# Moving v(tanh + 1) of a gated expert layer from two POOL operations to one DVE operation

**Profiler page.** One profiled execution on the slowest core, in us unless ns is written; L12 is line 12 of the kernel. 1 busy time (PEld: TensorE's weight loads), 2 busy tenths in 40 slices (PEclk: granted clock), 3 DMA queues, 4 the chain that ended last, 5 costly groups with the idle time before them and its releaser, 6 DMA issues.

```text
span 1505.6 us, 21304 instructions
## 1 busy us (share of the span) xinstructions
PE 1392.1 (92%) x7281; PEld 807.9 (54%) x7281; DVE 793.5 (53%) x2117; ACT 795.1 (53%) x1862; POOL 611.2 (41%) x494
## 2 busy tenths in 40 slices
PE   6999869999999999999999999999999999998885
PEld 4566445565555555555555555555555555544542
DVE  4327664545574556555564548455655554444333
ACT  0112335666566555656566555655655565556640
POOL 1000025553556344634465355634464365523320
PEclk9859979999999999999999999999999999999997
DMA  7012000000000000000000000000000000000000
GB/s 202 4 56 70 1 1 1 1 1 1 1 1 1 13 3 1 1 1 15 1 1 2 14 1 1 1 1 14 2 0 1 8 1 1 1 8 1 1 7 8
DMA packets 20420, 16.95 MB, mean 11 GB/s; under 512 B 5893, under 2 KB 16602, under 8 KB 20186
## 3 DMA queue, kind: packets, MB, share of 16 engines
q1 hardware_dynamic: 20314, 15.59, 3.8%
HBM read 13.49 MB, written 2.10 MB: 10 GB/s over the span
## 4 chain that ended last, share of the span: by engine, by line
PE 64%; DVE 12%; ACT 7%; issue 5%; POOL 1%; DVEq 0%; ACTq 0%; POOLq 0%
PE psum L1522 10%; PE psum L1551 8%; PE psum L1537 8%; PE psum L1343 6%; PE psum L1482 6%; DVE negmax L1114 4%; PE psum L1344 4%; PE psum L1345 4%; ACT arena L822 3%; PE psum L1582 3%; PE psum L1565 3%; PE psum L1573 2%; PE psum L1339 2%; PE psum L1451 2%; PE psum L1452 1%
## 5 line engine op out<-in xcount | busy, mean ns | idle before, releaser
L675 POOL TENSOR_TENSOR arena<-arena,rden 128x1024 f32<-128x1024 f32 (+3 forms) x256 | 323.4, 1274 | 550.6 <-DVE rden L1120 550.5
L822 ACT ACTIVATE arena<-psum,negmax 128x512 f32<-128x512 f32 (+3 forms) x512 | 264.0, 527 | 165.4 <-DVE negmax L1114 154.5
L1114 DVE TENSOR_REDUCE negmax<-psum 128x2 f32<-128x1024 f32 (+3 forms) x256 | 204.9, 821 | 128.8 <-PE psum L1526 127.0
L683 POOL TENSOR_TENSOR tmp_s<-act_t,vg 128x512 f32<-128x512 f32 x112 | 143.2, 1278 | 292.1 <-DVE vg L1080 292.1
L1522 PE MATMUL psum<-ks,qs 64*128 64x512 f32 (+3 forms) x1024 | 199.0, 478 | 14.6 <-ACT arena L822 12.5
L837 ACT ACTIVATE arena<-psum 128x1024 f32<-128x1024 f32 (+3 forms) x256 | 173.3, 707 | 66.1 <-PE psum L1537 66.1
L1551 PE MATMUL psum<-arena 128*64 128x128 f32 (+3 forms) x1024 | 192.6, 457 | 1.1 <-DVE x L1141 0.9
L1537 PE MATMUL psum<-ident,arena 128*128 128x128 f32 x1280 | 176.9, 277 | 6.5 <-ACT arena L802 4.2
L1537 PEld LDWEIGHTS psum<-ident,arena 128*128 128x128 f32 x1280 | 143.3, 140 | 66.3 <-issue 48.1
L1070 DVE SCALAR_TENSOR_TENSOR tmp_u<-psum,cols,gate_b 128x512 f32<-128x512 f32 x128 | 95.8, 748 | 108.9 <-PE psum L1345 106.3
L778 ACT ACTIVATE act_t<-psum,half_b 128x512 f32<-128x512 f32 x128 | 88.2, 689 | 117.5 <-PE psum L1345 117.1
(11 more groups left out here) (230 smaller groups left out, 2183.6 us busy)
## 6 DMA issues: line engine op xcount, KB each, us to landing
x<-in_L_attn_input_seq SPq DMA_DIRECT2D x8, 256.0 KB, 3.0
arena<-in_L_ffn_w_out SPq DMA_DIRECT2D x2, 1024.0 KB, 5.4
out_x<-x SPq DMA_DIRECT2D x8, 256.0 KB, 2.3
arena<-in_L_attn_qkv_w SPq DMA_DIRECT2D x1, 1536.0 KB, 10.6
arena<-in_L_ffn_W SPq DMA_DIRECT2D x1, 1024.0 KB, 6.9
wo<-in_L_attn_out_w SPq DMA_DIRECT2D x1, 512.0 KB, 10.9
act_t<-in_L_wmod SPq DMA_DIRECT2D x1, 384.0 KB, 3.5
vg<-in_L_wmod SPq DMA_DIRECT2D x1, 384.0 KB, 3.1
```

Of the source, the lines that this page charges most:

```text
L675: done("B", "gP", pool.tensor_tensor(p, p, rden[:, j % 2, i, :].unsqueeze(2).broadcast_to([P, 2, (TILES[i] + 1) * P]), ALU.mult))
L683: done("E", "gs", pool.tensor_tensor(tmp_s[:], act_t[:, m % 2, :], vg[:, m % 2, :], ALU.mult))
L822: done("B", "aex", act.activation(tile_prob(i)[:, a], tile_scores(it, i)[:, a], ACT.Exp, bias=negmax[at], accum_out=den[at]))
L1114: done("B", "vnm", dve.reduce_max(negmax[:, j % 2, i, :], tile_scores(it, i), AX_X, negate=True))
```

**Starting point.**

| | before |
|---|---|
| median of 3 runs | 1502.85 us (1501.9 to 1503.28) |
| profiled execution, its own time | 1507.49 us |
| span of the profiled execution | 1505.6 us |
| busy: PE, DVE, ACT, POOL | 92%, 53%, 53%, 41% |
| busy from 540 to 720 us (180 us): PE, DVE, ACT, POOL | 173.97, 103.84, 107.36, 89.18 us |
| granted TensorE clock, mean | 0.969 |

**Task.**

```python
h1 = _lora_in(xf, W1, b1, A1, B1)
h3 = _lora_in(xf, W3, b3, A3, B3)
g = jax.nn.silu(h1) * h3
y_e = _lora_out(g, W2, b2, A2, B2)
y = jnp.einsum('te,ted->td', gates, y_e)
```

**Patch.** In the table `E` of steps 2 to 8, POOL's place for the product is taken out and DVE gets place 9, the one behind v at place 8. So `swiglu` on POOL is not called any more, and `e_swiglu` on DVE, until now called in the first step alone, is called for all 128 chunks. No other place, buffer, bank or semaphore changes.

```diff
 E = dict(pitch=10,
          PE=dict(G=0, h3=2, h1=6, w2=19, turn=171),
          ACT=dict(G=0, t=7, out=165),
-         DVE=dict(u=3, v=8, res=173, g=None),
-         POOL=dict(s=8),
+         DVE=dict(u=3, v=8, res=173, g=9),
+         POOL=dict(s=None),
          bank=dict(h1=(0, 0), h3=(0, 0), G=0, y=2))
```

**Forecast.** The prediction took PE to set the pace where the change acts. It summed 10 us of longer waits less 1.7 us and 3 us to about 5 us slower: 1508 us, range 1493 to 1527 us.

**Outcome.** About level: a run takes 0.44% less time than it did.

The kernel with the product on DVE took 1497.37 us (median of 5 runs, 1496.69 to 1497.72) where the kernel before took 1503.28 us (5 runs); the ratio is 0.9956, 95% interval 0.9941 to 0.997. It is faster, by about 0.4%.

The account below looks back on a forecast made before the run.

Parts of the forecast that it names:

- The step that PE sets the pace and hardly waits for POOL, so that 1.7 us can come back directly: Between 180 and 1400 us PE issues almost without a break; its waits for POOL, 1.7 us in all, can come back.
- The step that DVE gains 76 us: The 112 operations added to DVE, at 0.68 us each as in the first step, give DVE 76 us more.
- The step that the added load lengthens PE's waits by about 10 us: PE's waits for DVE, about 30 us, grow as load over idle share, 1.38 to 1.86, and gain 10 us.
- The step that the relief is 3 us: Layernorm and gate chains on DVE run quicker without 224 POOL product operations; 3 us off PE's waits.
- The step that the new operation can be held by the normalisations that stay: The new DVE operation reads two SBUF tiles, so POOL's remaining normalisations can hold it too; no separate size given.
- The strongest way to the other side: Held small DVE operations free more than 76 us; PE's waits for DVE shrink by a third; about 1492 us; faster 0.27.

**Why the prediction was wrong.**

The main cause: while a POOL product ran, certain DVE operations could not finish (they were held), and at three of the sixteen chunks of a step PE was about to wait for them. All times of this paragraph are the stretch from the first to the last w2 matmul. With v (tanh + 1) left out on every engine it was 1170.4 us; with POOL's two operations per chunk kept, but on other data and awaited by nobody, it was 1181.3 us, so these operations cost 10.9 us (about 0.8 us of it by delaying a normalisation in the last step); with one DVE operation per chunk in their place it was 1176.8 us, so the new operations cost 6.4 us. Together that is the change from 1181.1 to 1176.8 us. The prediction had the same two terms with the wrong sizes, 3 us of relief (and 1.7 us of waits for POOL) against 10 us of cost, and so the wrong sign: 1508 us forecast, slower, and 1497.37 us measured, faster. That the measured time lies within its range of 1493 to 1527 us says nothing for the mechanism.

- The step that PE sets the pace and hardly waits for POOL, so that 1.7 us can come back directly. The first half held. Of the direct return nothing was seen: with POOL busy as before on other data, and w2 not waiting for it, the kernel took 1502.31 us, ratio 0.9996 (0.9986 to 1.0005), which alone would leave room for 1.7 us, but the stretch was 1181.3 us, as before.
- The step that DVE gains 76 us. It got 77.3 us of new operations, but its busy time rose by 35.9 us only, mostly because others took 34 us less: the means of the zD operations fell from 541 to 361 ns, of one layernorm operation of stage C from 512 to 266 ns, of the LSTM's cell update from 1259 to 692 ns. The cell update had been held by a normalisation that now runs at another time; the others had been held mainly by products.
- The step that the added load lengthens PE's waits by about 10 us. It cost 6.4 us. The estimate spread the new operations evenly over DVE's load; in truth they count at a few places. With chunks 2, 6 and 8 alone moved to DVE the stretch was 1176.8 us, the same as with all sixteen, so the other thirteen cost the path no more on DVE than on POOL. Set against the kernel without any product, matmul by matmul, one step of the kernel with three chunks moved loses 0.42 us next to chunk 2 and 0.55 us at chunk 9, where u has to wait behind the new operation of chunk 8 and PE's wait for u rises from 0.98 to 1.53 us; no other single place loses 0.1 us.
- The step that the relief is 3 us. This is the step that failed. It was 10.9 us. One hold was seen (1.21 us in place of 0.16 us), and its price was put down without a count. The trace of the kernel before had the count: about 30 holds by products, of 0.6 to 1.1 us each, and a sign of them in the means, 541 ns for zD where the same operation for stages C and F took 344 and 342 ns. All but two of the holds lie at chunks 2, 6 and 8, at operations that feed the transposes or stand ahead of u and v on DVE. Moving these three chunks alone gave a ratio of 0.9963 (0.9951 to 0.9976), and moving the other thirteen 1.0008 (0.9998 to 1.0017).
- The step that the new operation can be held by the normalisations that stay. It never was: 681 to 694 ns over 128 of them, and in the trace of after no normalisation runs at the same time as one. Other operations are still held so: the layernorm operation of stage C still took 266 ns in the mean, where that of stage F took 162.
- The strongest way to the other side named the right mechanism, with a wrong condition: that what is freed on DVE must exceed the 76 us added. It freed 34 us and still won, because the operations held at three chunks stood on the path and most of the new ones did not.

How a hold looks: a POOL product of 602.71 to 604.00 us, and a 128x4 DVE operation of 602.81 to 604.02 us that usually takes 0.16 us. It ends just behind the POOL operation; a wider one ends later, with more of its own work left (the 128x128 operations of zD some 80 ns behind, the LSTM's 128x512 cell update 546 ns behind the normalisation). The operations that read one tile from PSUM and one from SBUF were not held: u took 739 to 752 ns in all 128 cases of the kernel before, though 41 of them ran at least partly beside a product, as here:

```profile
609.38 1.29 POOL L683 TENSOR_TENSOR tmp_s<-act_t,vg 128x512 f32<-128x512 f32 x1
...
609.77 0.74 DVE L1070 SCALAR_TENSOR_TENSOR tmp_u<-psum,cols,gate_b 128x512 f32<-128x512 f32 x1
```

The Trainium skill, page "SBUF — State Buffer", section "Who interferes with whom", says that DVE and GpSimd share a pair of SBUF ports under an exclusive lock, which a DVE instruction needs if it has two SBUF inputs (against a GpSimd instruction that reads SBUF) or runs in a two-port mode, as `tensor_scalar` may. The trace agrees: the held forms have two SBUF inputs, or are `TENSOR_SCALAR`, as zD (1441 ns at most in place of 343). That the ports are the reason is the page's account; the runs show the hold, not the port.

**What to carry to other kernels.**

An operation moved from one engine to another also moves what it blocks: before pricing the busy time that is added, list the groups of the engine that was held by the old one (here DVE, held by POOL), and look for means far above those of the same shape elsewhere. Where such holds are few and sit on the path, moving only the operations that cause them can give the gain: here 21 of 112 did as much as all. Added busy time cost here, on an engine that is 55% busy, only where it stood ahead of something that another engine waits for, not in proportion to load; and freed time that stood ahead of nothing, as the LSTM's cell update, gave nothing back.

**What the runs showed of the hardware that was not expected.**

A held DVE operation waits for the whole POOL operation and not for a share of it: four zD operations that took 1.12 us with no POOL operation beside them took 3.46 us beside the end of a normalisation and two POOL products of 1.28 us. The 34 us of DVE time that the change freed had been charged as busy, not as waiting, so the list of DVE's waits did not show them.
